# Time mix of a recurrent layer: another order on ScalarE and in the load queue, the first v in quarters, and products of ones on TensorE

## The chip, the core and the metric

The program runs on one core of one Trainium2 chip. TensorE does matrix products, VectorE and ScalarE elementwise work, GpSimd slower elementwise work, and SyncE (SP) issues most DMA transfers. The metric is the device time of one execution in microseconds; before the change it was 2184.74 us, the median of three runs (2184.62 to 2191.27).

## The reference

Five stages follow one another on x of shape 8 x 256 x 512: a recurrent time mix, a channel mix, self-attention, cross-attention and an MLP. The change lies in the first. Its core, per batch:

```python
xa = _ln(x, ln1_w, ln1_b)
sx = concatenate([state[:, i0 + 1][:, None], xa[:, :-1]], axis=1) - xa
t = tanh((xa + sx * maa_x) @ maa_w1).reshape(B, L, 5, -1)
m = einsum('blfd,fdc->blfc', t, maa_w2)             # mw, mk, mv, mr, mg
xw = xa + sx * (maa_w + mw)                          # and xk, xv, xr, xg
w = exp(-exp(time_decay + tanh(xw @ decay_w1) @ decay_w2))
r, k, v = xr @ Wr.T, xk @ Wk.T, xv @ Wv.T;  g = silu(xg @ Wg.T)
def step(s, inp):                                    # per head, 16 x 16 state
    a = k_l[..., :, None] * v_l[..., None, :]
    return a + w_l[..., None] * s, einsum('bhs,bhst->bht', r_l, faaaa * a + s)
y = group_norm(outs) * gn_w + gn_b
x = x + y * g @ Wo.T
```

## The kernel before

`time_mix` keeps channels on the 128 partitions (4 channel tiles of 128) and the 256 positions along them. The recurrence runs on VectorE as a scan along positions. For that each batch has 8 units: a unit is half of a channel tile's values, 8 state columns, each row spread over 16 partitions. v is stored to memory (`v_rows`, L407) and read back spread out, 1 MB a unit (`load_unit`, L412 to L419), into a ring of 4 buffers. GpSimd multiplies a unit by k (`unit_kv`, L673), VectorE scans it with the decays (L565) and multiplies by r (`unit_read`, L572), TensorE sums it into y (L923), and then its buffer is free for the unit four later.

Beside the units of batch n, in the same step, run the projections of batch n + 1, the group norm and output of batch n - 1, and the layer norm of batch n + 2. What runs beside which unit is written out by hand: every engine has `start`, `step` and `finish`, and each engine works strictly in its written order, held by semaphores. The steps are 0 to 7 (`over_four_stages`); 1 to 4 are two turns of a loop, the others unrolled.

Five mixes a batch (v, k, w for the decay, r, g) go one after another: TensorE makes the mixer product (L875), VectorE multiplies it by the shift (`mix`, L505) and adds xa (`add`, L510), TensorE projects it. The decay takes two products: a hidden one of 64 rows (`decay_hidden`, L892), a tanh on ScalarE (`decay_tanh`, L719), a second product (L899), then an exponential (L725) and `widen` (L731), which gives the scan its decays. One PSUM tile, `ps_proj`, is used by all projections, so r may start only when ScalarE has read the decay out of it. In VectorE's order, the mix j of the next batch stands beside unit j + 1; unit 1 also has the statistics of x two batches ahead (L142), unit 6 the bonus product r times k (L522).

On SP the order is, in a step: x of n + 2 (waits for nothing late), the first state of n + 1, the residual of n - 1 (which waits until the result before it has left `res`), the units 3 to 7 (each waits for its buffer), v of n + 1 stored, its landing awaited, the units 0 to 2 of n + 1. On ScalarE the four scalings of the group norm (`norm_scale`, L777) wait for VectorE, and the decay's tanh stands behind them. In the start TensorE runs 18 products of ones (`WARM`) before its first real work.

Of the kernel before, what the change touches and what calls it, by code (L numbers as in the profile page):

```python
# [10 lines left out]
P = 128  # L11
B = 8
L = 256
C = 512
CT = C // P
# [10 lines left out]
TQ = 4  # L26
QR = P // TQ
LQ = L // TQ
WARM = 18
UNITS = 8  # L30
UW = S // 2
RING = 4
# [216 lines left out]
def time_mix(nc, held, x_in, x_out, first_state, v_rows, weights):  # L249

    with ExitStack() as ctx:
# [61 lines left out]
        x_loaded = sem("x_loaded", 16)  # L313
        res_loaded = sem("res_loaded", 16)
        s0_loaded = sem("s0_loaded", 16)
        v_stored = sem("v_stored", 16 * TQ, 1)
        unit_loaded = [sem(f"unit{r}_loaded", 16 * UNITS // RING) for r in range(RING)]
        x_stored = sem("x_stored", 16, 1)
# [6 lines left out]
        mix_acted = sem("mix_acted", 1)  # L325
        mix_ps = sem("mix_ps", 5, 1)
        mix_scaled = sem("mix_scaled", 5, 1)
        mix_added = sem("mix_added", 5, 1)
# [46 lines left out]
        ORDER = ["maa_v", "maa_k", "maa_w", "maa_r", "maa_g"]  # L375
        V, K, W, R, G = range(1, 6)
        SLOT = [0, 1, 0, 1, 2]
        ln.normed_done.ahead = 2

        block = ctx.enter_context(nc.Block())  # L380

        @block.sync
        def _(sp):
            grant(sp, [x_stored, v_stored])
            sp.dma_start(x[0][:, :, :], x_in[0, :, :].rearrange("(t p) c -> p t c", p=P)).then_inc(x_loaded.sem, 16)
            loads = [(vecs, "time_vecs"), (fixed, "fixed"), (prev, "prev1"), (w_mix1, "maa_w1"), (w_mix2, "maa_w2")]
            for tile, name in loads:
                sp.dma_start(tile[:, :, :], weights[name]).then_inc(first_in.sem, 16)

            def load_x(n, par):  # L390
# [12 lines left out]

            def store_v(n, par):
                sp.wait_ge(proj_out.sem, proj_out.at(n, V))
                for j in range(TQ):
                    sp.dma_start(v_rows[par].rearrange("(c q j) l -> j q c l", q=QR, j=TQ)[j],  # L407
                                 vT[j * QR:(j + 1) * QR, :, 0:L]).then_inc(v_stored.sem, 16)
                sp.wait_ge(v_stored.sem, v_stored.all(n))
                sp.sem_inc(passed.sem, 1)  # L410

            def load_unit(n, par, u):  # L412

                sp.wait_ge(unit_summed.sem, unit_summed.at(n, u + 1 - RING))
# [12 lines left out]
            def start():  # L427
                sp.dma_start(w_proj["v"][:, :, :], weights["Wv"]).then_inc(wv_in.sem, 16)
                load_s0(0, 0)
                load_x(1, 1)  # L430
                for tile, name in [(w_proj["k"], "Wk"), (w_dec1, "decay_w1"), (w_proj["r"], "Wr")]:
                    sp.dma_start(tile[:, :, :], weights[name]).then_inc(proj_in.sem, 16)
                sp.dma_start(w_dec2[:, :], weights["decay_w2"]).then_inc(proj_in.sem, 16)
                for tile, name in [(w_proj["g"], "Wg"), (pick, "pick"), (head_sum, "head_sum"), (w_proj["o"], "Wo"),
                                   (head_out, "head_out")]:
                    sp.dma_start(tile[:, :, :], weights[name]).then_inc(weights_in.sem, 16)
                store_v(0, 0)
                for u in range(RING - 1):
                    load_unit(0, 0, u)

            def step(n, par, prev_batch, next_batch, second_next):
                if second_next:
                    load_x(n + 2, par)
                if next_batch:
                    load_s0(n + 1, 1 - par)
                if prev_batch:
                    load_residual(n - 1)
                for u in range(RING - 1, UNITS):
# [12 lines left out]
        @block.vector  # L461
        def _(dve):
# [43 lines left out]
                   .then_inc(mix_scaled.sem, 1)  # L506

            def add(n, j):
                dve.wait_ge(mix_scaled.sem, mix_scaled.at(n, j + 1))
                dve.tensor_tensor(mixed[SLOT[j]][:, :, :], mixed[SLOT[j]][:, :, :], xa[:, :, 1:L + 1], ALU.add)\  # L510
                   .then_inc(mix_added.sem, 1)
# [176 lines left out]
        def _(act):  # L688
# [13 lines left out]
            def v_out(n, par):  # L702
# [3 lines left out]
                act.wait_ge(read_out.sem, read_out.all(n - 2))  # L706
                act.activation(vT[:, :, 1:L + 1], ps_proj[:, :, :], ACT.Copy).then_inc(proj_out.sem, 1)

            def k_out(n, par):
                act.wait_ge(proj_ps.sem, proj_ps.at(n, K))  # L710
                act.activation(kT[par][:, :, 1:L + 1], ps_proj[:, :, :], ACT.Copy).then_inc(proj_out.sem, 1)
# [72 lines left out]
            def start():  # L784
# [2 lines left out]
                for part in range(2):  # L787
                    turned_out(0, part)
                mix_tanh(0)
                v_out(0, 0)  # L790
                k_out(0, 0)
                decay_tanh(0)
                decay(0)
# [7 lines left out]
            def step(n, par, prev_batch, next_batch, second_next):  # L801
# [14 lines left out]
                widen(n, 2)  # L816
                if next_batch:
                    k_out(n + 1, 1 - par)
                if prev_batch:
                    norm_scale(n - 1)  # L820
                if next_batch:
                    decay_tanh(n + 1)
                if second_next:
                    ln.scalar_normalise(act, n + 2, par)
                widen(n, 3)
# [25 lines left out]
        def _(pe):  # L851
# [25 lines left out]
                r.then_inc(mix_ps.sem, 1)  # L877

            def project(n, j, f):
                pe.wait_ge(mix_added.sem, mix_added.at(n, j + 1))  # L880
# [5 lines left out]
                r.then_inc(proj_ps.sem, 1)  # L886

            def decay_hidden(n):
                pe.wait_ge(mix_added.sem, mix_added.at(n, W))
                pe.wait_ge(proj_out.sem, proj_out.at(n, K))  # L890
                for c in range(CT):
                    r = pe.matmul(ps_proj[0:DD, 0, :], w_dec1[:, c, :], mixed[SLOT[2]][:, c, :],  # L892
                                  start=c == 0, stop=c == CT - 1)
                r.then_inc(dec_hidden.sem, 1)

            def decay_out(n):
# [54 lines left out]
            def output(n, later, t):  # L951
# [9 lines left out]
                if t == TT - 1:  # L961
                    r.then_inc(out_ps.sem, 1)

            def start():
                pe.wait_ge(warm_set.sem, 1)
                for i in range(WARM):
                    pe.matmul(ps_y[:, i % CT, :], warm[:, 0:P], warm[:, :], start=True, stop=True)
                pe.wait_ge(first_in.sem, 16 * 5)
                for part in range(2):
                    ln.tensor_turn(pe, 0, part)  # L970
                pe.wait_ge(weights_ready.sem, 2)
                hidden(0, False)
                mixer(0, 0)
                mixer(0, 1)
                pe.wait_ge(wv_centred.sem, 1)
                project(0, 0, "v")
                mixer(0, 2)
                pe.wait_ge(proj_in.sem, 16 * 4)
                project(0, 1, "k")
# [46 lines left out]
                    unit_part(n, par, u)  # L1026

            def finish(n):
                variance(n, 0)
                for i in range(2):  # L1030
                    spread_rstd(n, i)
                for t in range(TT):
                    output(n, 0, t)

# [1368 lines left out]
```

## Time and profile before

| | us |
|---|---|
| profiled execution, whole | 2187.54 |
| its span | 2185.5 |
| median of three runs | 2184.74 |
| step 0, from its first scan | 87.40 |
| steps 1 to 5 | 87.55, 85.39, 91.00, 85.84, 85.34 |
| step 6 | 82.38 |
| step 7 and what follows, to the next stage's first load | 104.37 |

A step is counted here from its first scan to the next step's. The last row runs from 672.00, the start of step 7's scan, to 776.37.
### The profile page before, as it was taken

What the parts mean: (1) busy time and instruction counts of PE and PEld (TensorE: products, weight loads), DVE (VectorE), ACT (ScalarE), POOL (GpSimd) and SP (SyncE); (2) the same over time, 40 slices, a digit from 0 to 9 for tenths busy, and PEclk for the clock granted to TensorE, in tenths of its full rate; (3) what the DMA queues carried; (4) which work ended last, traced back from release to release, by engine and by line L of the source; (5) the groups of instructions that cost most, each with busy time, mean ns of one, the idle gap of its engine ahead of it and who ended that gap; (6) DMA issues with size and microseconds to landing.
All of it is one profiled execution on the core that took longest, in us unless ns stands there. A gap on an engine that the chain in (4) does not pass through costs nothing. (4 is left out here: it accounts for less than half of the span.)

```text
span 2185.5 us, 36015 instructions
## 1 busy us (share of the span) xinstructions
PE 1924.1 (88%) x12804; PEld 1533.3 (70%) x12804; DVE 1597.2 (73%) x2722; ACT 964.6 (44%) x2335; POOL 486.2 (22%) x238
## 2 busy tenths in 40 slices
PE   8889998999996459959999996799999958999998
PEld 6656666666563248847788885677877747999997
DVE  4897988889888657747777774777877647666664
ACT  1313222322222134437777774676777744222231
POOL 0443443444435300000000010101111012222321
PEclk9989989889898679979999998799999979999999
DMA  5454445445544232240000101401210042010000
GB/s 176 113 115 122 120 120 129 111 115 127 119 132 117 57 109 87 77 138 30 30 30 29 49 20 42 140 26 53 79 44 34 20 131 80 22 36 19 19 20 20
DMA packets 67331, 167.08 MB, mean 76 GB/s; under 512 B 9392, under 2 KB 25008, under 8 KB 58352
## 3 DMA queue, kind: packets, MB, share of 16 engines
q1 hardware_dynamic: 62832, 156.93, 25.5%
q10 hardware_dynamic: 4352, 8.39, 1.0%
q8 instruction: 68, 1.11, 0.2%
q14 instruction: 79, 0.65, 0.1%
HBM read 140.14 MB, written 25.17 MB: 76 GB/s over the span
## 5 line engine op out<-in xcount | busy, mean ns | idle before, releaser
L673 POOL TENSOR_TENSOR tm_unit<-tm_unit,tm_kT 128x2040 f32<-128x2040 f32 x64 | 269.5, 4210 | 437.2 <-DVE tm_unit L572 239.9
L565 DVE TENSOR_TENSOR_SCAN tm_unit<-tm_wide,tm_unit 128x512 f32<-128x512 f32 x256 | 291.6, 1199 | 8.1 <-POOL tm_unit L673 3.9
L1722 ACT ACTIVATE ca_prob<-ca_low,ca_low_min 128x256 f32<-128x256 f32 x256 | 127.0, 498 | 83.9 <-DVE ca_low_min L1528 76.9
L1722 ACT ACTIVATE sa_prob<-sa_low,sa_low_min 128x256 f32<-128x256 f32 x256 | 127.0, 497 | 82.5 <-DVE sa_low_min L1528 80.5
L244 PE MATMUL ff_ps_hid<-ff_lnT_hi,ff_w_hi 128*128 128x256 f32 x512 | 146.5, 286 | 7.2 <-issue 4.4
L572 DVE TENSOR_TENSOR tm_unit<-tm_unit,tm_rT 128x2048 f32<-128x2048 f32 x64 | 150.4, 2350 | 0.1
L1520 DVE TENSOR_TENSOR sa_low<-sa_ps_score,sa_mask_neg 128x512 f32<-128x512 f32 x128 | 82.4, 685 | 91.9 <-PE sa_ps_score L1850 91.7
L246 PE MATMUL ff_ps_hid<-ff_lnT_hi,ff_w_lo 128*128 128x256 f32 x512 | 145.6, 284 | 0.0
L245 PE MATMUL ff_ps_hid<-ff_lnT_lo,ff_w_hi 128*128 128x256 f32 x512 | 145.3, 284 | 0.0
L1520 DVE TENSOR_TENSOR ca_low<-ca_ps_score,ca_mask_neg 128x512 f32<-128x512 f32 x128 | 82.2, 684 | 75.5 <-PE ca_ps_score L1850 75.3
L2164 POOL TENSOR_TENSOR ff_gel<-ff_gel,ff_pre 128x1024 f32<-128x1024 f32 x32 | 77.6, 2424 | 262.5 <-DVE ff_gel L2104 262.5
L923 PE MATMUL tm_ps<-tm_unit,tm_pick 128*32 128x256 f32 x1024 | 80.0, 432 | 45.4 <-DVE tm_unit L572 45.4
L244 PE MATMUL ff_ps_out<-ff_w_hi,ff_hid_hi 128*128 128x512 f32 x256 | 102.5, 400 | 9.2 <-DVE ff_hid_lo L2116 9.2
L505 DVE TENSOR_TENSOR tm_mixed<-tm_ps,tm_shift 128x1024 f32<-128x1024 f32 x40 | 48.7, 1216 | 77.3 <-PE tm_ps L875 77.0
L1528 DVE CUSTOM_DVE_ANT_0 ca_low<-ca_low,ca_mask_add 128x256 f32<-128x256 f32 x256 | 104.1, 461 | 0.0
L244 PEld LDWEIGHTS ff_ps_hid<-ff_lnT_hi,ff_w_hi 128*128 128x128 f32 x512 | 97.9, 191 | 8.8 <-issue 4.8
L875 PE MATMUL tm_ps<-tm_mix_act,tm_w_mix 64*128 64x256 f32 x320 | 92.0, 434 | 11.2 <-ACT tm_mix_act L698 9.9
L245 PE MATMUL ff_ps_out<-ff_w_lo,ff_hid_hi 128*128 128x512 f32 x256 | 101.6, 397 | 0.0
L246 PE MATMUL ff_ps_out<-ff_w_hi,ff_hid_lo 128*128 128x512 f32 x256 | 101.6, 397 | 0.0
L1528 DVE CUSTOM_DVE_ANT_0 sa_low<-sa_low,sa_mask_add 128x256 f32<-128x256 f32 x256 | 101.3, 450 | 0.0
L245 PEld LDWEIGHTS ff_ps_hid<-ff_lnT_lo,ff_w_hi 128*128 128x128 f32 x512 | 98.2, 192 | 1.0
L246 PEld LDWEIGHTS ff_ps_hid<-ff_lnT_hi,ff_w_lo 128*128 128x128 f32 x512 | 97.7, 191 | 0.0
(315 smaller groups left out, 5411.3 us busy)
## 6 DMA issues: line engine op xcount, KB each, us to landing
tm_unit<-v_rows SPq DMA_DIRECT2D x64, 1024.0 KB
ff_stage<-in_w SPq DMA_DIRECT2D x16, 512.0 KB, 4.8
tm_x<-in_x SPq DMA_DIRECT2D x8, 512.0 KB, 16.3
v_rows<-tm_vT SPq DMA_DIRECT2D x32, 128.0 KB, 3.3
tm_res<-in_x SPq DMA_DIRECT2D x8, 512.0 KB, 4.0
x_stage<-tm_res ACTq DMA_DIRECT2D x8, 512.0 KB, 8.2
cm_x<-x_stage SPq DMA_DIRECT2D x8, 512.0 KB
cm_res<-x_stage SPq DMA_DIRECT2D x8, 512.0 KB
```

Of the source, the lines that this page charges most:

```text
L244: pe.matmul(out, a[0], b[0], start=start, stop=False)
L245: pe.matmul(out, a[0], b[1], start=False, stop=False)
L246: return pe.matmul(out, a[1], b[0], start=False, stop=stop)
L565: r = dve.tensor_tensor_scan(buf[:, i, :], decays, buf[:, i, :], 0.0, ALU.mult, ALU.add)
L572: dve.tensor_tensor(buf[:, :, :], buf[:, :, :], rT[par][:, c, :].unsqueeze(1).broadcast_to([P, UW, L]), ALU.mult)\
L673: pool.tensor_tensor(buf[:, :, 1:L], buf[:, :, 1:L], kT[par][:, c, 1:L].unsqueeze(1).broadcast_to([P, UW, L - 1]), ALU.mult)\
L875: r = pe.matmul(ps_mix[:, c, :], w_mix2[rows, f // 2, c * P:(c + 1) * P], mix_act[rows, f // 2, :], start=True, stop=True)
L923: r = pe.matmul(ps_y[j * QR:(j + 1) * QR, c, :], pick[:, quad, :], unit[u % RING][:, s, :], start=quad == 0, stop=False)
L1520: dve.tensor_tensor(low[h % LIVE][:, :, :], ps_score[h % 2][:, :, :], mask_neg[m][:, :, :], ALU.mult)\
L1528: r = dve.tensor_tensor_reduce(low[h % LIVE][:, t, :], low[h % LIVE][:, t, :], mask_add[m][:, t, :], 1.0, 3.0e38, ALU.add, ALU.min, low_mi ...
L1722: r = act.activation(prob[h % LIVE][:, t, :], low[h % LIVE][:, t, :], ACT.Exp, bias=low_min[h % LIVE][:, t:t + 1], scale=-1.0, accum_out=r ...
L2164: pool.tensor_tensor(gel[g % 2][:, :, :], gel[g % 2][:, :, :], pre[g % 2][:, :, :], ALU.mult)\
```

## The change

1. ScalarE: `decay_tanh` comes ahead of `norm_scale`.
2. The decay's mix is no longer added on VectorE. TensorE takes the hidden product of the mix and then that of xa, with the same weights, into the same place: eight products instead of four. `mix_added` counts four a batch.
3. SP: in a step, unit 3 goes ahead of x and the first state, unit 4 ahead of the residual.
4. First batch: v is projected, read out, stored and awaited one channel tile at a time, with two units loaded behind the first tile and one behind the second.
5. TensorE: 22 products of ones instead of 18 at the very start, and more (`keep_warm`) between the first transposes, products and mixers and between the products of the finish.

```diff
-WARM = 18
+WARM = 22
...
-                store_v(0, 0)
-                for u in range(RING - 1):
-                    load_unit(0, 0, u)
+                for c in range(CT):
+                    if c < CT - 1:
+                        sp.wait_ge(first_v_out.sem, c + 1)
+                    else:
+                        sp.wait_ge(proj_out.sem, proj_out.at(0, V))
+                    for j in range(TQ):
+                        rows = v_rows[0].rearrange("(c q j) l -> c j q l", c=CT, j=TQ)[c, j]
+                        sp.dma_start(rows, vT[j * QR:(j + 1) * QR, c, 0:L]).then_inc(first_v_stored.sem, 16)
+                    sp.wait_ge(first_v_stored.sem, 16 * TQ * (c + 1))
+                    for u in range(2 * c, min(2 * c + 2, RING - 1)):
+                        load_unit(0, 0, u)
+                sp.sem_inc(v_stored.sem, v_stored.per)
...
             def add(n, j):
+                if j == 2:
+                    return
...
+            def first_v(par):
+                for c in range(CT):
...
+                    source = ps_proj if c % 2 == 0 else ps_y
+                    act.activation(vT[:, c, 1:L + 1], source[:, c, :], ACT.Copy)\
+                       .then_inc((proj_out if c == CT - 1 else first_v_out).sem, 1)
...
             def decay_hidden(n):
-                pe.wait_ge(mix_added.sem, mix_added.at(n, W))
+                pe.wait_ge(mix_scaled.sem, mix_scaled.at(n, W))
                 pe.wait_ge(proj_out.sem, proj_out.at(n, K))
                 for c in range(CT):
-                    r = pe.matmul(ps_proj[0:DD, 0, :], w_dec1[:, c, :], mixed[SLOT[2]][:, c, :],
-                                  start=c == 0, stop=c == CT - 1)
+                    pe.matmul(ps_proj[0:DD, 0, :], w_dec1[:, c, :], mixed[SLOT[2]][:, c, :], start=c == 0, stop=False)
+                    r = pe.matmul(ps_proj[0:DD, 0, :], w_dec1[:, c, :], xa[:, c, 1:L + 1], start=False, stop=c == CT - 1)
...
+            def keep_warm(count):
+                for i in range(count):
+                    pe.matmul(ps_y[:, i % CT, :], warm[:, 0:P], warm[:, :], start=True, stop=True)
...
                 for part in range(2):
                     ln.tensor_turn(pe, 0, part)
+                    keep_warm(2)
                 pe.wait_ge(weights_ready.sem, 2)
                 hidden(0, False)
+                keep_warm(4)
                 mixer(0, 0)
+                keep_warm(4)
                 mixer(0, 1)
                 pe.wait_ge(wv_centred.sem, 1)
-                project(0, 0, "v")
+                first_v()
...
             def finish(n):
+                pe.wait_ge(y_copied.sem, y_copied.all(n))
+                keep_warm(3)
                 variance(n, 0)
+                keep_warm(8)
                 for i in range(2):
                     spread_rstd(n, i)
+                    keep_warm(1)
+                keep_warm(6)
```

SP's queue at the head of step 5, before: x, the first state and the residual stand ahead of the units (`tm_unit3` is unit 3 or 7 of a batch, by its ring buffer).

```order
L395 DMA tm_x1<-in_x 128x2x512
L401 DMA tm_s0_0<-in_ctx 128x4x16
L424 DMA tm_res<-in_x 128x2x512
L418 DMA tm_unit3<-v_rows1 128x1x2048
L418 DMA tm_unit0<-v_rows1 128x1x2048
L418 DMA tm_unit1<-v_rows1 128x1x2048
L418 DMA tm_unit2<-v_rows1 128x1x2048
```

The same place after the change.

```order
L422 DMA tm_unit3<-v_rows1 128x1x2048
L399 DMA tm_x1<-in_x 128x2x512
L405 DMA tm_s0_0<-in_ctx 128x4x16
L422 DMA tm_unit0<-v_rows1 128x1x2048
L428 DMA tm_res<-in_x 128x2x512
L422 DMA tm_unit1<-v_rows1 128x1x2048
L422 DMA tm_unit2<-v_rows1 128x1x2048
```

Unit 3 moved past x, the state and the residual, unit 4 past the residual.

ScalarE's order in step 5, before: k's copy, the four scalings of the group norm, the decay's tanh (`tm_dec_act`), the layer norm, the widening, the decay.

```order
L711 ACTIVATE tm_kT0<-tm_ps1 128x4x256
L777 ACTIVATE tm_y_sb<-tm_y_sb,tm_vecs 128x256 x4
L719 ACTIVATE tm_dec_act<-tm_ps1 64x256
L175 ACTIVATE tm_ln_normed<-tm_x1,tm_ln_offset,tm_ln_rstd 128x512 x2
L731 ACTIVATE tm_wide<-tm_decay_e 128x2x255
L725 ACTIVATE tm_decay_e<-tm_ps1,tm_vecs 128x256 x4
```

After the change.

```order
L738 ACTIVATE tm_kT0<-tm_ps1 128x4x256
L746 ACTIVATE tm_dec_act<-tm_ps1 64x256
L804 ACTIVATE tm_y_sb<-tm_y_sb,tm_vecs 128x256 x4
L175 ACTIVATE tm_ln_normed<-tm_x1,tm_ln_offset,tm_ln_rstd 128x512 x2
L758 ACTIVATE tm_wide<-tm_decay_e 128x2x255
L752 ACTIVATE tm_decay_e<-tm_ps1,tm_vecs 128x256 x4
```

The tanh and the scalings changed places; the decay itself stays behind the widening.

## Rows read from the trace of the kernel before

**Rows 1.** Busy time by stretch: us, then each engine's busy time, TensorE's clock, DMA

```profile
154.50:589.62 435.12, 405.61 (x2156) 276.85 (x2148) 385.75 (x337) 119.91 (x205) 185.58 (x81) 0.91 0.50 120
...
589.62:672.00 82.38, 77.65 (x426) 52.63 (x420) 75.75 (x63) 20.19 (x33) 35.73 (x17) 0.94 0.47 124
```

**Rows 2.** VectorE's timeline, batch step 5: start, length, engine, line, operation, idle before

```profile
518.92 1.28 DVE L142 BATCH_NORM_STATS2 tm_ln_stats<-tm_x 128x6 f32<-128x512 f32 x2
...
528.83 4.33 DVE L510 TENSOR_TENSOR tm_mixed<-tm_mixed,tm_xa 128x1024 f32<-128x1024 f32 x1
...
565.54 1.23 DVE L505 TENSOR_TENSOR tm_mixed<-tm_ps,tm_shift 128x1024 f32<-128x1024 f32 x1 [5.14 <-PE tm_ps L875]
```

**Rows 3.** Groups of instructions by line: busy us, mean ns, idle before

```profile
L510 DVE TENSOR_TENSOR tm_mixed<-tm_mixed,tm_xa 128x1024 f32<-128x1024 f32 x40 | 62.6, 1564 | 1.4
```

**Rows 4.** One line's instructions: duration in ns, shortest, median, longest

```profile
L510 DVE TENSOR_TENSOR tm_mixed<-tm_mixed,tm_xa x40: 1224/1225/5390, 31.1 to 650.4; 128x1024 f32<-128x1024 f32 x40
```

**Rows 5.** Timeline, batch step 2, around the decay products

```profile
289.20 1.94 PE L892 MATMUL tm_ps<-tm_mixed,tm_w_dec 128*64 128x256 f32 x8
...
291.90 2.08 ACT L777 ACTIVATE tm_y_sb<-tm_y_sb,tm_vecs 128x256 f32<-128x256 f32 x4 [6.18 <-DVE tm_y_sb L582]
...
293.88 0.36 ACT L719 ACTIVATE tm_dec_act<-tm_ps 64x256 f32<-64x256 f32 x1
...
294.30 3.78 PE L899 MATMUL tm_ps<-tm_dec_act,tm_w_dec 64*128 64x256 f32 x8 [3.15 <-ACT tm_dec_act L719]
...
303.57 8.80 PE L884 MATMUL tm_ps<-tm_mixed,tm_w_r 128*128 128x256 f32 x32
```

**Rows 6.** Timeline, batch step 0, around the decay products

```profile
122.03 1.99 PE L899 MATMUL tm_ps<-tm_dec_act,tm_w_dec 64*128 64x256 f32 x8 [0.47 <-ACT tm_dec_act L719]
...
131.66 9.41 PE L884 MATMUL tm_ps<-tm_mixed,tm_w_r 128*128 128x256 f32 x32 [3.92 <-DVE tm_mixed L510]
...
142.16 1.22 DVE L522 TENSOR_TENSOR tm_rkf<-tm_kT,tm_rT 128x1024 f32<-128x1024 f32 x1 [3.94 <-ACT tm_rT L715]
```

**Rows 7.** GpSimd's timeline: products on unit 3, unit 4, batch steps 4 and 5

```profile
442.90 3.81 POOL L673 TENSOR_TENSOR tm_unit<-tm_unit,tm_kT 128x2040 f32<-128x2040 f32 x1 [12.18 <-DMA tm_unit<-v_rows]
...
451.44 3.81 POOL L673 TENSOR_TENSOR tm_unit<-tm_unit,tm_kT 128x2040 f32<-128x2040 f32 x1 [3.59 <-DMA tm_unit<-v_rows]
...
528.27 3.81 POOL L673 TENSOR_TENSOR tm_unit<-tm_unit,tm_kT 128x2040 f32<-128x2040 f32 x1 [12.02 <-DMA tm_unit<-v_rows]
...
537.75 3.81 POOL L673 TENSOR_TENSOR tm_unit<-tm_unit,tm_kT 128x2040 f32<-128x2040 f32 x1 [4.53 <-DMA tm_unit<-v_rows]
```

**Rows 8.** SyncE's queue, timeline, batch step 5

```profile
498.18 0.40 SPq L395 DMA_DIRECT2D tm_x<-in_x  x1
...
514.67 0.37 SPq L424 DMA_DIRECT2D tm_res<-in_x  x1
```

**Rows 9.** DMA issues of the time mix: count, size, median us to landing

```profile
tm_x<-in_x SPq DMA_DIRECT2D x8, 512.0 KB, 16.3
...
tm_res<-in_x SPq DMA_DIRECT2D x7, 512.0 KB, 4.1
```

**Rows 10.** Busy time by stretch, in the start

```profile
30.40:37.20 6.80, 6.06 (x14) 4.40 (x15) 4.12 (x4) 0.00 (x0) 0.00 (x0) 0.50 0.00 0
```

**Rows 11.** Timeline, the start: warm-up products, and VectorE's shift

```profile
1.68 10.41 PE L967 MATMUL tm_ps<-tm_warm 128*128 128x256 f32 x36 [1.68 <-DVE tm_warm L464]
...
72.48 3.32 DVE L492 TENSOR_TENSOR tm_shift<-tm_xa 128x1024 f32<-128x1024 f32 x1 [0.81 <-ACT tm_xa L206]
```

**Rows 12.** Timeline, last batch step and what follows it

```profile
696.64 4.57 DVE L565 TENSOR_TENSOR_SCAN tm_unit<-tm_wide,tm_unit 128x512 f32<-128x512 f32 x4 [3.90 <-POOL tm_unit L673]
...
751.38 2.07 PE L948 MATMUL tm_ps_turn<-tm_rstd_quarters,tm_head_out 128*128 128x256 f32 x4 [2.64 <-ACT tm_rstd_quarters L765]
...
760.45 5.59 PE L958 MATMUL tm_ps<-tm_w_o,tm_yg 128*128 128x512 f32 x8 [4.14 <-DVE tm_yg L588]
...
766.74 3.60 PE L958 MATMUL tm_ps<-tm_w_o,tm_yg 128*128 128x512 f32 x8
```

More of the change, by code:

```diff
@@ L315, in time_mix @@
         s0_loaded = sem("s0_loaded", 16)
+        first_v_ps = sem("first_v_ps", 0)
+        first_v_out = sem("first_v_out", 0)
+        first_v_stored = sem("first_v_stored", 0)
         v_stored = sem("v_stored", 16 * TQ, 1)
@@ L327, in time_mix @@
         mix_scaled = sem("mix_scaled", 5, 1)
-        mix_added = sem("mix_added", 5, 1)
+        mix_added = sem("mix_added", 4, 1)
         dec_hidden = sem("dec_hidden", 1)
@@ L377, in time_mix @@
         SLOT = [0, 1, 0, 1, 2]
+        ADDED = [1, 2, None, 3, 4]
         ln.normed_done.ahead = 2
@@ L436, in start @@
                     sp.dma_start(tile[:, :, :], weights[name]).then_inc(weights_in.sem, 16)
[L437 to L439 removed]
+                for c in range(CT):
[10 more added lines that the diff above has]
+                sp.sem_inc(v_stored.sem, v_stored.per)
             def step(n, par, prev_batch, next_batch, second_next):
+                load_unit(n, par, RING - 1)
                 if second_next:
@@ L445, in step @@
                     load_s0(n + 1, 1 - par)
+                load_unit(n, par, RING)
                 if prev_batch:
                     load_residual(n - 1)
-                for u in range(RING - 1, UNITS):
+                for u in range(RING + 1, UNITS):
                     load_unit(n, par, u)
@@ L707, in v_out @@
                 act.activation(vT[:, :, 1:L + 1], ps_proj[:, :, :], ACT.Copy).then_inc(proj_out.sem, 1)
+            def first_v(par):
+                for c in range(CT):
+                    if c < CT - 1:
+                        act.wait_ge(first_v_ps.sem, c + 1)
+                    else:
+                        act.wait_ge(proj_ps.sem, proj_ps.at(0, V))
+                    source = ps_proj if c % 2 == 0 else ps_y
+                    act.activation(vT[:, c, 1:L + 1], source[:, c, :], ACT.Copy)\
+                       .then_inc((proj_out if c == CT - 1 else first_v_out).sem, 1)
             def k_out(n, par):
@@ L789, in start @@
                 mix_tanh(0)
-                v_out(0, 0)
+                first_v(0)
                 k_out(0, 0)
@@ L818, in step @@
                     k_out(n + 1, 1 - par)
+                if next_batch:
+                    decay_tanh(n + 1)
                 if prev_batch:
                     norm_scale(n - 1)
-                if next_batch:
-                    decay_tanh(n + 1)
                 if second_next:
@@ L879, in project @@
             def project(n, j, f):
-                pe.wait_ge(mix_added.sem, mix_added.at(n, j + 1))
+                pe.wait_ge(mix_added.sem, mix_added.at(n, ADDED[j]))
                 pe.wait_ge(proj_out.sem, proj_out.at(n, j))
@@ L886, in project, with first_v @@
                 r.then_inc(proj_ps.sem, 1)
+            def first_v():
+                pe.wait_ge(mix_added.sem, mix_added.at(0, ADDED[0]))
+                pe.wait_ge(proj_out.sem, proj_out.at(0, 0))
+                for m in range(CT):
+                    out = ps_proj[:, m, :] if m % 2 == 0 else ps_y[:, m, :]
+                    for c in range(CT):
+                        r = pe.matmul(out, w_proj["v"][:, c, m * P:(m + 1) * P], mixed[SLOT[0]][:, c, :],
+                                      start=c == 0, stop=c == CT - 1)
+                    r.then_inc((proj_ps if m == CT - 1 else first_v_ps).sem, 1)
             def decay_hidden(n):
-                pe.wait_ge(mix_added.sem, mix_added.at(n, W))
+                pe.wait_ge(mix_scaled.sem, mix_scaled.at(n, W))
                 pe.wait_ge(proj_out.sem, proj_out.at(n, K))
                 for c in range(CT):
-                    r = pe.matmul(ps_proj[0:DD, 0, :], w_dec1[:, c, :], mixed[SLOT[2]][:, c, :],
-                                  start=c == 0, stop=c == CT - 1)
+                    pe.matmul(ps_proj[0:DD, 0, :], w_dec1[:, c, :], mixed[SLOT[2]][:, c, :], start=c == 0, stop=False)
+                    r = pe.matmul(ps_proj[0:DD, 0, :], w_dec1[:, c, :], xa[:, c, 1:L + 1], start=False, stop=c == CT - 1)
                 r.then_inc(dec_hidden.sem, 1)
@@ L962, in output @@
                     r.then_inc(out_ps.sem, 1)
+            def keep_warm(count):
+                for i in range(count):
+                    pe.matmul(ps_y[:, i % CT, :], warm[:, 0:P], warm[:, :], start=True, stop=True)
             def start():
                 pe.wait_ge(warm_set.sem, 1)
-                for i in range(WARM):
-                    pe.matmul(ps_y[:, i % CT, :], warm[:, 0:P], warm[:, :], start=True, stop=True)
+                keep_warm(WARM)
                 pe.wait_ge(first_in.sem, 16 * 5)
```

## The prediction

> **What bounds the kernel now.** I read the busy times by stretch first, then VectorE's timeline through one batch step, then what TensorE, ScalarE, GpSimd and the DMA queue do where VectorE stops. The change touches the time mix alone; behind it stands a barrier, so what it gains or loses there goes into the time whole. The five batch steps in the middle take 435.12 us, 87.0 each, with VectorE busy 385.75 of them, and the sixth takes 82.38 [rows 1]. So VectorE's chain sets the pace, and its idle places are the price list. Step 5 shows them: its longest stop is 5.14 us at the last mix of the batch, and an add of two on-chip tiles takes 4.33 us [rows 2]. The median add takes 1.23, so over 40 adds 62.6 - 40 x 1.23 = 13.4 us are stretching [rows 3, 4].
>
> The 5.14 us come from ScalarE's order. Decay's first product ends on TensorE about 291.1 us, but its tanh stands behind four scalings that wait 6.18 us for VectorE; it runs at 293.88, TensorE restarts at 294.30 after 3.15 us idle, at half clock (3.78 us for what takes 1.99 elsewhere), and the r projection takes 8.80 [rows 5, 6]. Step 0 has no such scalings and is the control: tanh at once, TensorE idle 0.47 us. Then another stop appears: TensorE idles 3.92 us before r (which waits for ScalarE's decay, behind the widening, behind VectorE's scan), r takes 9.41, and VectorE waits 3.94 us for it at the bonus product [rows 6].
>
> The stretched add begins 0.56 us after GpSimd's product on unit 3, which DMA released late: 528.27 in step 5, after SP had stood until 514.67 before it let the residual and then unit 3 go [rows 2, 7, 8]. When units queue, they come 8.54 us apart in step 4 and 9.48 in step 5 [rows 7].
>
> **The change part by part.**
>
> *ScalarE order.* The tanh comes ahead of the scalings, so the 5.14 us go. The scalings now wait for decay's product, later at most by the 1.94 us that it grows, and the gate that needs them stands behind a scan of 4.57 [rows 12]: free. Next late is r, as in step 0. There the wait was 3.94; steps 1 to 6 have one more VectorE instruction ahead of it (the gate, of the add's size, 1.2), which leaves 2.8, and if TensorE keeps its clock, because its idle time before r shrinks from 3.92 by the 1.94 of the new products, r ends 2.3 earlier and 0.5 remains. Between 0.5 and 2.8 I take 2.0, nearer the row that exists. Net 3.1 us a step.
>
> *The add of the decay mix on TensorE.* Four more products cost 1.94 us a batch at full clock [rows 5]; VectorE loses one add of 1.23. Behind that mix TensorE runs the k projection, a unit's sums and the next mixer, which is as long as what VectorE has left there, so VectorE would come early and wait: I count 0 for the add, with 0 to 1.23 x 6 as bounds, and the 1.94 only where TensorE leads, at the start.
>
> *Load order on SP.* Unit 3 now goes ahead of x and of the first state, unit 4 ahead of the residual. Unit 3 no longer stands behind the residual's wait (514.67), so it lands before VectorE has read unit 1, which GpSimd waits for anyway: GpSimd's product then lies beside a scan, and the stretching of the add goes: 3.1 us in step 5. Of the 13.4 the longest add, 5.39 at the start [rows 4], holds 4.2; the other 9.2 are three adds like that of step 5, two of them (6.2) in steps 1 to 5 and one (3.1) in step 6.
>
> The Trainium skill, "SBUF — State Buffer", section "SBUF: two separate sides", says that VectorE with two SBUF inputs and a GpSimd instruction that reads SBUF exclude each other for a whole instruction. The trace agrees: GpSimd's product ends at 532.08, the add at 533.16, one undisturbed add later. By that rule the whole 3.1 us go when unit 3 is early; were it only a slowing by the DMA traffic, which stays, none would.
>
> The price is x. In step 5 it was issued at 498.18 [rows 8]; now only when TensorE has summed the batch's last unit, and behind 1 MB more. Before, x took 16.3 us to land (median) where the residual, the same 512 KB into an emptier queue, took 4.1 [rows 9]: loads wait behind units. So x came about 514.5 and was wanted at 518.92; one unit later is 514.5 + 9.48 = 524.0, a wait of 5.1 us at the batch's statistics. Behind that wait on VectorE stand the read of unit 1, thus TensorE's sum, the free buffer for unit 5, and GpSimd's unit 3.
>
> The skill's "DMA: Bandwidth & Descriptors", section "Queues, rings and completion order", speaks against the change here: each DMA engine takes its work in ring order. By that rule the 5.1 us are real in all five steps that load an x; by a free sharing of the engines x would land in time and they would be 0. The 16.3 against 4.1 agrees with it.
>
> It is not simply added, because the load chain then paces the step. Its work in a batch: 8 units at 8.54 to 9.48, 68.3 to 75.8 us, and four transfers of 512 KB (x, residual, result, v). From the residual's issue to unit 3's use are 13.6 us, 4.1 more than a unit, so one such transfer holds the units up for at most 4.1; by bytes it is half a unit over what the landing times suggest to be twice the engines, an estimate of 2.4. Sum 77.9 to 85.4, middle 81.6. VectorE's chain: 87.0 - 3.1 - 6.2/5 = 82.7. The two are so close that each sometimes waits for the other, so I take 83.0: 4.0 us a step, 20 in five steps. Bounds: 79.5 (37 us) to 86.5 (2.5 us).
>
> *Step 6 and step 7.* Step 6 loads no x: 82.38 - 3.1 - 3.1 of stretching = 76.2; I take 78, since x's 2 us of load work are gone and the other loads are not, a gain of 4.4 (2 to 6). In step 7 VectorE stops twice for 3.90 us on a late unit (one of the two rows is shown) [rows 12]; with unit 3 ahead of the residual I take half back, 4 (0 to 7.8).
>
> *First v by tiles.* v's first quarter leaves TensorE before the other three, and units 0 and 1 are asked for at once. But the second tile's store is issued behind these two units and SP waits for it, so two units' time, 19 us, passes before unit 2, and unit 3 and x come hardly sooner than before; and what then holds VectorE is the shift at 72.48, released by ScalarE and not by a unit [rows 11]. Value 0, bounds -3 to +3.
>
> *Products of ones.* They keep TensorE's clock at its high level where it fell: 6.8 us at half clock (1.2 of 2.4 GHz) in the start, all of it mixer and v [rows 10], give 3.4 back. Four more warm-up products at 0.58 each (10.41 for 18) lengthen the warm-up by 2.3 [rows 11]; part of that lies in the wait for the normalised x, and I count 1.0. The shift's 3.32 is stretched too; I count half of the 2.1, 1.0. With the 1.94 of the decay, 3.4 + 1.0 - 1.0 - 1.94 = 1.5 (-2 to +4). At the end the spread runs 2.07 where half of that is enough, twice, and the first half of the output 5.59 against 3.60 for the second [rows 12]: 4.1, less 1.1 for products that outlast their wait: +3 (0 to 4).
>
> Sum: 20 + 4.4 + 4 + 0 + 1.5 + 3 = 32.9 us. The profiled execution took 2187.5 (span 2185.5 and 2.0 around it): 2154.6. The median of the runs is 2.8 below that execution, so I forecast 2152.
>
> **The rivals.**
>
> *The load chain takes over.* Units at 9.48 and whole hand-overs make a step 86.5, with VectorE waiting 5 us at the statistics. For it: steps in which every unit is released by DMA. Against: the 8.54. Gain 2.5 + 4.4 + 2 + 3 + 1 = 13: 2172.
>
> *Slower: x behind unit 3.* Place: the statistics in unit 1 of steps 1 to 5. Price: 5.1 us each, not given back later if the load chain, held up by v's landing and late buffers, needs more than 87.0. It decides when a step takes more than 87.0 + 13/5 = 89.6, the 13 being what the other places give. At 92, 25 - 13 = 12 us slower: 2197. Against: in step 5 the units already ran back to back and the step still took 85.3.
>
> *The wait only moves.* r comes late by all of step 0's 3.94, and the clock falls before r as there. Net 1.2 instead of 3.1 in six steps, 11 us less: 2163. For it: step 0 is the only row of that order.
>
> *More than counted.* Units at 8.5 and VectorE without its add: steps at 79.5, step 7 whole: 37 + 6 + 7.8 + 4 = 55: 2130.
>
> **How the numbers follow.** My forecast, 2142 to 2160, has 0.42; the wait that moves 0.20 (2157 to 2168), the load chain 0.20 (2163 to 2182), more than counted 0.12, slower 0.06. 0.3%, 6.6 us, is what a measurement of this kernel can tell from none. The load chain's case reaches into that with a third of its chance: same 0.07; faster 0.87; slower 0.06. The range 2133 to 2174 leaves out half of the case below, the upper part of the load chain's and the slower one.
>
> **What would show it.** Right: the decay's second product less than 1 us after its first, and the last mix's wait under 1 us in steps 1 to 6; a new wait of 0.5 to 3 us at the bonus product; no add over 2 us in steps 4 to 6; a new wait for x before the statistics in steps 1 to 5, 1 to 6 us; steps of 80 to 86; full clock from 17 to 60 us and in the last output. Wrong: no wait for x (then steps come below 80), or x's wait over 6 us with steps above 87; GpSimd's products stretched against the shift or the reads in new places; TensorE at half clock over r in every step.

## The result and the profile after

The change makes the kernel a little faster: 2181.47 us (median of twelve runs) against 2190.27, a ratio of 0.9946 (95% interval 0.9924 to 0.9967). The forecast was 2152, range 2133 to 2174. The direction was right, the size was not: 32.9 us were forecast, the medians lie 8.8 apart, and a second measurement below gives a ratio of 0.9967. The ratio leaves out the two longest of the twelve times, which count as slow since they are over 1.5% above the fastest, and without them the medians lie 11.9 apart. Single times of the new kernel spread from 2157 to 2198, those of the one before from 2181 to 2200. The profiled execution of the new kernel took 2189.28 (span 2187.2), so the table below shows one of its longer ones.

| stretch of the profiled execution | before, us | after, us | gain forecast | gain found |
|---|---|---|---|---|
| start, to the first scan | 67.10 | 64.36 | 1.5 | 2.7 |
| step 0 | 87.40 | 89.32 | 0 | -1.9 |
| steps 1 to 5 | 435.12 | 443.08 | 20 | -8.0 |
| step 6 | 82.38 | 79.72 | 4.4 | 2.7 |
| step 7, to its last scan | 65.25 | 62.48 | 4 | 2.8 |
| the rest of the time mix | 39.12 | 36.54 | 3 | 2.6 |

The last row ends at the next stage's first load, which moved from 776.37 to 775.50. So every stretch stayed within its forecast bounds but those with a late x, steps 0 to 5. The four later stages took 1411.7 us instead of 1409.1.

The same stretches by engine (us, then the busy time of TensorE, its weight loads, VectorE, ScalarE and GpSimd, TensorE's clock, DMA), as in [rows 1]:

```profile
0.00:64.36 64.36, 61.25 (x264) 47.40 (x265) 31.27 (x48) 15.28 (x29) 11.48 (x8) 1.00 0.55 174
...
153.68:596.76 443.08, 406.15 (x2196) 277.84 (x2188) 369.92 (x332) 120.10 (x205) 173.68 (x81) 0.93 0.50 119
596.76:676.48 79.72, 76.05 (x436) 52.24 (x428) 72.18 (x62) 20.21 (x33) 33.31 (x17) 0.98 0.48 124
...
738.96:775.50 36.54, 27.77 (x144) 15.65 (x142) 10.00 (x10) 8.81 (x14) 0.00 (x0) 0.98 0.13 43
```

In steps 1 to 5 VectorE is busy for 15.8 us less than in [rows 1] and idle for 23.8 us more (73.2 instead of 49.4). Of the 15.8, five adds are 6.1 and the stretching 9.7. What it waited for there, before:

```profile
DVE tm_mixed L505 <- PE tm_ps L875: 40.9, 16, 6.6
DVE tm_now L529 <- PE tm_ps_turn L913: 5.7, 5, 1.4
...
DVE tm_rkf L522 <- ACT tm_rT L715: 0.5, 1, 0.5
```

and after (us, times, longest):

```profile
DVE tm_mixed L520 <- PE tm_ps L902: 37.2, 16, 4.0
DVE tm_ln_stats L142 <- DMA tm_x<-in_x: 17.7, 5, 5.3
DVE tm_rkf L539 <- ACT tm_rT L742: 9.3, 5, 3.3
DVE tm_now L546 <- PE tm_ps_turn L951: 6.9, 5, 1.4
```

The waits for x are new, those at the bonus product grew by 8.8, and the waits at the mixes fell by 3.7 only. Step 4 shows how these hang together (start, length, engine, line; in brackets the idle time before and what ended it), the answer to [rows 2, 5 and 8]:

```profile
419.12 4.56 DVE L582 TENSOR_TENSOR_SCAN tm_unit<-tm_wide,tm_unit 128x512 f32<-128x512 f32 x4
...
438.43 1.29 DVE L142 BATCH_NORM_STATS2 tm_ln_stats<-tm_x 128x6 f32<-128x512 f32 x2 [4.58 <-DMA tm_x<-in_x]
...
448.57 1.23 DVE L520 TENSOR_TENSOR tm_mixed<-tm_ps,tm_shift 128x1024 f32<-128x1024 f32 x1 [1.79 <-PE tm_ps L902]
...
460.96 1.23 DVE L520 TENSOR_TENSOR tm_mixed<-tm_ps,tm_shift 128x1024 f32<-128x1024 f32 x1 [2.83 <-PE tm_ps L902]
...
472.48 1.22 DVE L520 TENSOR_TENSOR tm_mixed<-tm_ps,tm_shift 128x1024 f32<-128x1024 f32 x1 [2.63 <-PE tm_ps L902]
...
482.52 1.23 DVE L520 TENSOR_TENSOR tm_mixed<-tm_ps,tm_shift 128x1024 f32<-128x1024 f32 x1
...
496.11 1.22 DVE L539 TENSOR_TENSOR tm_rkf<-tm_kT,tm_rT 128x1024 f32<-128x1024 f32 x1 [3.29 <-ACT tm_rT L742]
...
442.36 1.31 PE L961 MATMUL tm_ps<-tm_unit,tm_pick 128*32 128x256 f32 x16 [3.45 <-DVE tm_unit L589]
...
444.75 3.78 PE L902 MATMUL tm_ps<-tm_mix_act,tm_w_mix 64*128 64x256 f32 x8
448.46 9.54 PE L911 MATMUL tm_ps<-tm_mixed,tm_w_v 128*128 128x256 f32 x32
...
484.98 10.04 PE L911 MATMUL tm_ps<-tm_mixed,tm_w_r 128*128 128x256 f32 x32 [2.49 <-ACT tm_decay_e L752]
...
420.51 0.40 SPq L399 DMA_DIRECT2D tm_x<-in_x  x1
...
442.38 3.81 POOL L690 TENSOR_TENSOR tm_unit<-tm_unit,tm_kT 128x2040 f32<-128x2040 f32 x1 [10.71 <-DVE tm_unit L589]
```

The last mix (482.52) waits for nothing: the 5.14 us of [rows 2] are gone. But VectorE stops 4.58 us for x at 433.85. Behind it stands the read of unit 1, so TensorE idles for 3.45 us, and its granted clock is 0.56, close to the lower of its two levels, in the stretch that follows:

```profile
442.36:448.46 6.10, 6.10 (x26) 3.42 (x26) 4.42 (x4) 1.35 (x2) 3.95 (x2) 0.56 0.49 118
```

v's mixer and projection take 3.78 and 9.54 us. TensorE then leads: VectorE waits at the second, third and fourth mix. Last, TensorE idles 2.49 us before r, which takes 10.04. GpSimd's product at 442.38 was released by VectorE's read, not by its load as in [rows 7]. So it was in most places of steps 1 to 5. Before (us, times, longest):

```profile
POOL tm_unit L673 <- DVE tm_unit L572: 155.7, 24, 13.4
POOL tm_unit L673 <- DMA tm_unit<-v_rows: 96.8, 17, 12.2
```

and after:

```profile
POOL tm_unit L690 <- DVE tm_unit L589: 247.1, 36, 12.4
POOL tm_unit L690 <- DMA tm_unit<-v_rows: 24.8, 5, 5.8
```

The loads hardly pace the steps any more.

x took 17.2 us to land (median of eight, 16.3 in [rows 9]), as it did before; in steps 1 to 5 it is issued later.

Step 3 is the exception: VectorE waits only 0.20 us for x there, since it had lost time before. The step opens the loop's second turn. TensorE's branch back takes 3.47 us (3.4 to 5.0 in every kernel here), TensorE idles 2.18 us, and VectorE stops at the first mix, ahead of the statistics (the branch's row gives count, then ns: shortest, median, longest):

```profile
L102 PEldq COMPARE_BRANCH  x2: 83/1775/3467, 333.3 to 509.3; - x2
...
337.06 1.02 PE L886 MATMUL tm_ps_turn<-tm_xa,tm_w_mix 128*128 128x256 f32 x2 [2.18 <-issue]
...
350.39 1.23 DVE L520 TENSOR_TENSOR tm_mixed<-tm_ps,tm_shift 128x1024 f32<-128x1024 f32 x1 [3.98 <-PE tm_ps L902]
...
353.07 1.29 DVE L142 BATCH_NORM_STATS2 tm_ln_stats<-tm_x 128x6 f32<-128x512 f32 x2 [0.20 <-DMA tm_x<-in_x]
```

### The profile page after: what moved, and what is told of

The parts are those of the page before. It is cut to its first block and busy times, and to the rows that moved or that the text cites. A ratio compares the mean times of both kernels' runs of the same rounds, so it can differ in the third digit from the quotient of the medians.

```text
span 2187.2 us, 36299 instructions
## 1 busy us (share of the span) xinstructions
PE 1940.9 (89%) x12938; PEld 1549.1 (71%) x12938; DVE 1577.0 (72%) x2714; ACT 965.5 (44%) x2338; POOL 477.2 (22%) x238
## 5 line engine op out<-in xcount | busy, mean ns | idle before, releaser
L1569 DVE TENSOR_TENSOR sa_low<-sa_ps_score,sa_mask_neg 128x512 f32<-128x512 f32 x128 | 82.4, 686 | 89.6 <-PE sa_ps_score L1899 89.5
L902 PE MATMUL tm_ps<-tm_mix_act,tm_w_mix 64*128 64x256 f32 x320 | 86.6, 415 | 8.2 <-ACT tm_mix_act L715 8.1
## 6 DMA issues: line engine op xcount, KB each, us to landing
tm_x<-in_x SPq DMA_DIRECT2D x8, 512.0 KB, 17.2
x_stage<-tm_res ACTq DMA_DIRECT2D x8, 512.0 KB, 15.8
```

Source lines behind the costliest of these rows:

```text
L902: r = pe.matmul(ps_mix[:, c, :], w_mix2[rows, f // 2, c * P:(c + 1) * P], mix_act[rows, f // 2, :], start=True, stop=True)
L1569: dve.tensor_tensor(low[h % LIVE][:, :, :], ps_score[h % 2][:, :, :], mask_neg[m][:, :, :], ALU.mult)\
```

## The experiments

**x first again.** In the changed kernel, x and the state go ahead of unit 3.

```diff
+                if second_next:
+                    load_x(n + 2, par)
+                if next_batch:
+                    load_s0(n + 1, 1 - par)
                 load_unit(n, par, RING - 1)
-                if second_next:
-                    load_x(n + 2, par)
-                if next_batch:
-                    load_s0(n + 1, 1 - par)
                 load_unit(n, par, RING)
```

> The changed kernel with one thing undone: x and the first state go ahead of unit 3 again, unit 3 and unit 4 stay ahead of the residual. Theory X (the late x took the gain): the waits at the batch's statistics (25.1 us over seven batches) go, TensorE no longer idles for unit 1's sum (14.1 us in steps 1 to 5) and keeps its clock for v; steps 1 to 5 come to 82 to 84 us each instead of 88.6, the whole to some 2160, 0.985 to 0.988 of the kernel before. Theory T (TensorE's own work became the bound, x only shows in a place where VectorE would wait for the mixers anyway): the waits at the mixes grow by what x gives back, and the time stays within 5 us of the changed kernel, 0.993 to 0.997.

Measured: 2149.16 us, 0.9832 (0.9808 to 0.9857), beyond theory X. Steps 1 to 5:

```profile
150.44:561.52 411.08, 387.23 (x2196) 267.05 (x2188) 369.47 (x331) 120.12 (x205) 174.01 (x81) 0.97 0.52 128
```

VectorE's work is the same as with x late (369.92), the steps are 82.2 us each, TensorE is busy 18.9 us less for the same products. x was issued at 307.35, ahead of the scan of its step at 313.1. Its late place costs 443.08 - 411.08 = 32.0 us in these five steps (29.3 by the changed kernel's second profile, below).

**The new load order alone**, in the kernel before (the lines of part 3 of the change).

> The kernel before with the new load order alone. Theory X: the wait for x (about 5 us a step) costs more than the early unit 3 gives back (the stretched adds, about 2 us a step), and what stands after it adds TensorE's idle time: 10 to 25 us slower than the kernel before, 1.005 to 1.011. Theory T: both are small beside TensorE's own stop before the decay, which stays: within 0.3% of the kernel before.

Measured: 2189.60, 1.0016 (0.9997 to 1.0034), the time that theory T gave, but not for its reason, since neither effect is small. VectorE waited 18.8 us for x in steps 1 to 5, which came to 441.07, and its adds took 52.6 us in all instead of the 62.6 of [rows 3]. The order by itself is worth nothing.

**The tanh alone**, in the kernel before (part 1).

> The kernel before with the tanh ahead of the four scalings alone. Theory X: the wait at the last mix goes (5.1 us a step) and r's wait takes 2 of it: 3 us in six steps, 0.991 to 0.993 of the kernel before. Theory T: TensorE loses its idle time of 3 us and its half clock, and since it is the bound the whole of 5 us and more comes through: 0.985 or below; or, if r's wait and the clock's fall only move behind the exponential, 0.997 to 1.0.

Measured: 2175.51, 0.9952 (0.9936 to 0.9969). Steps 1 to 5 came to 420.83, 14.3 less than before; 15.5 were forecast for them. The bonus product waited 1.93 to 3.46 us in each of these steps, where 2.0 was forecast. That is theory X's mechanism with less than its number: the whole gained some 10 us, where theory X had 15 to 20.

**The add back on VectorE**, in the changed kernel.

```diff
             def add(n, j):
-                if j == 2:
-                    return
...
-                    pe.matmul(ps_proj[0:DD, 0, :], w_dec1[:, c, :], mixed[SLOT[2]][:, c, :], start=c == 0, stop=False)
-                    r = pe.matmul(ps_proj[0:DD, 0, :], w_dec1[:, c, :], xa[:, c, 1:L + 1], start=False, stop=c == CT - 1)
+                    r = pe.matmul(ps_proj[0:DD, 0, :], w_dec1[:, c, :], mixed[SLOT[2]][:, c, :],
+                                  start=c == 0, stop=c == CT - 1)
```

> The changed kernel with the decay's add on VectorE again and four products instead of eight. Theory X: no change, within 3 us of the changed kernel (0.994 to 0.996 of the one before), since VectorE waits behind that mix in either case. Theory T: TensorE has 1.74 us less to do in every batch where VectorE waits for it, 8 to 14 us faster than the changed kernel, 0.988 to 0.991 of the kernel before.

Measured: 2187.14, 1.0011 (0.9993 to 1.0030), slower than either theory had it. But its time mix ended at 761.1, 14 us sooner than in the changed kernel's profile, with x late as before but v at full clock (no pass over 483 ns; 795 in the changed kernel's); the later stages, whose code is the same, took 1421 us. The waits for x were 3.6 to 4.5 us in four of steps 1 to 5, which came to 428.23. So a late x costs less where the clock stays up. Whether the add or chance kept it up, one profile can't tell, so this run said little on the add, and raised the question of what lengthens the later stages.

**Products of ones while TensorE waits for x**, x late.

```diff
+                    if second_next and u == 1:
+                        pe.wait_ge(mix_scaled.sem, mix_scaled.at(n + 1, 1))
+                        for i in range(6):
+                            pe.matmul(ps_mix[:, i % CT, :], warm[:, 0:P], warm[:, :], start=True, stop=True)
                     unit_part(n, par, u)
```

> The changed kernel, with six products of ones (3.5 us) into the mixers' PSUM tile ahead of unit 1's sum, where TensorE waits for VectorE, which waits for x; x stays late. Theory C (the late x costs through TensorE's clock: idle for 2.7 to 3.5 us at unit 1's sum, then half clock through v's mixer and projection): v's mixer takes 1.99 us and its projection 7.2 instead of 3.78 and 8.6 to 9.5, the waits at the next two mixes fall below 1 us, the wait for x itself stays at 4 to 5; 3 to 4 us in each step whose clock fell, 10 to 20 us in all, 0.985 to 0.990 of the kernel before. Theory S (the stop of VectorE for x is the loss itself, and TensorE would only wait longer elsewhere): within 4 us of the changed kernel, 0.993 to 0.997.

Measured: 2185.76, 0.9991 (0.9974 to 1.0007). Not faster in all; in the time mix it is. Step 4, around the wait:

```profile
432.66 2.75 PE L1073 MATMUL tm_ps<-tm_warm 128*128 128x256 f32 x12
435.34 1.07 PE L961 MATMUL tm_ps<-tm_unit,tm_pick 128*32 128x256 f32 x16
...
436.97 1.99 PE L902 MATMUL tm_ps<-tm_mix_act,tm_w_mix 64*128 64x256 f32 x8
438.89 7.17 PE L911 MATMUL tm_ps<-tm_mixed,tm_w_v 128*128 128x256 f32 x32
```

v is back at 1.99 and 7.17, and steps 1 to 5 take 431.42. But self-attention took 425.8 us instead of 409.9.

**The changed kernel once more**, for a second profile.

> The changed kernel itself once more, for a second profile, since its single times lie 40 us apart. Theory C: the time mix differs from the first profile's 775.5 us by more than 3 us, and the difference lies in the steps whose granted clock differs behind unit 1's sum. Theory S: the same waits for x and the same step times within 1 us each.

Measured: 2178.78, 0.9967 (0.9941 to 0.9993). The time mix took 767.4 instead of 775.5, steps 1 to 5 92.06, 83.55, 87.19, 86.90 and 90.69 (440.39). Same order of instructions, about the same waits for x in all (22.2 us in steps 0 to 5, 22.8 in the first profile), but where the clock fell differs from run to run: theory C.

**The decay ahead of the widening**, on top of x first. Two decay buffers let ScalarE compute the next batch's decay before it waits for VectorE's scan.

```diff
-        decay_e = sb("decay_e", [P, CT, L])
+        decay_e = [sb(f"decay_e{i}", [P, CT, L]) for i in range(2)]
...
-                act.wait_ge(wide_done.sem, wide_done.all(n - 1))
+                act.wait_ge(wide_done.sem, wide_done.all(n - 2))
...
-                widen(n, 3)
                 if next_batch:
-                    decay(n + 1)
+                    decay(n + 1, 1 - par)
+                widen(n, 3, par)
+                if next_batch:
                     r_out(n + 1, 1 - par)
```

> The kernel with x first (0.983 of the one before), with two buffers for the decays, so that ScalarE computes the decay ahead of the widening that waits for VectorE's scan. If r is late because its PSUM tile is freed late and the clock falls in that gap (2.5 us): the wait at the bonus product, 16.0 us over all batches, falls to under 5, and 8 to 12 us go: 0.977 to 0.980. If TensorE's amount of work sets the steps: the wait reappears at the mixes, 0.982 to 0.984.

Measured: 2127.05, 0.9727 (0.9702 to 0.9752), better than expected and faster than both kernels. Step 2, by ScalarE, TensorE and VectorE:

```profile
281.77 1.54 ACT L752 ACTIVATE tm_decay_e<-tm_ps,tm_vecs 128x256 f32<-128x256 f32 x4
283.54 0.60 ACT L758 ACTIVATE tm_wide<-tm_decay_e 128x510 f32<-128x510 f32 x1 [0.24 <-DVE tm_unit L582]
...
283.45 7.14 PE L912 MATMUL tm_ps<-tm_mixed,tm_w_r 128*128 128x256 f32 x32
...
293.70 1.30 DVE L539 TENSOR_TENSOR tm_rkf<-tm_kT,tm_rT 128x1024 f32<-128x1024 f32 x1
```

Steps 1 to 5, as a stretch:

```profile
147.31:544.07 396.76, 381.03 (x2192) 262.56 (x2188) 370.40 (x331) 119.45 (x205) 179.00 (x81) 0.99 0.52 132
```

r starts without a gap and takes 7.14 us; the bonus product waits for nothing in any step; the clock is at 0.99, and steps 1 to 5 take 79.4 each.

**The add back, with x first** (the fourth run's edit on the first run's kernel).

> The kernel with x first, with the decay's add on VectorE again and four products instead of eight: the part of the change on the add, without the late x around it. If TensorE paces the stretch from v to the decay (VectorE waits 2.63 us at the fourth mix in every step): the 1.74 us come out there, 6 to 10 us faster than with x first, 0.979 to 0.981. If it falls together with VectorE's own 1.23 us, no difference, 0.982 to 0.985. If the add on TensorE also keeps its clock up, slower: 0.986 or more.

Measured: 2162.19, 0.9894 (0.9867 to 0.9922). The time mix took 737.5 against 736.6 with x first; cross-attention took 433.7 instead of 423.3. A queue that loads instructions shows a difference too (packets, MB, share of 16 engines). With x first:

```profile
q8 instruction: 68, 1.11, 0.2%
```

and with the add back as well:

```profile
q8 instruction: 86, 1.41, 0.3%
```

**The same, with TensorE's program as long as before**: 17 warm-up products and 29 small ones instead of 22.

```diff
+                for i in range(29):
+                    pe.matmul(ps_y[0:32, i % CT, 0:64], warm[:, 0:32], warm[:, 0:64], start=True, stop=True)
```

> x first and the add on VectorE again, as in the eighth run, with 24 very small products more in the warm-up, so that TensorE's program before the later stages is as long as with x first. In the eighth run the time mix ended within 1 us of the kernel with x first, but cross-attention, whose code is the same, took 433.7 instead of 423.3 us, and the instruction queue moved 1.41 instead of 1.11 MB. Theory I (the length of TensorE's program decides how often a later loop's code is loaded again): 1.11 MB, cross-attention at 418 to 425, the whole within 4 us of x first, 0.981 to 0.985. Theory A (the add on VectorE itself costs it): 0.988 or more, 1.41 MB or not.

Measured: 2156.08, 0.9858 (0.9834 to 0.9882):

```profile
q8 instruction: 68, 1.11, 0.2%
```

The instruction loads are back and most of cross-attention's time with them (426.20), as theory I has it; the whole is a little outside its 4 us and not clear of x first. Steps 1 to 5 took 413.94 with the add on VectorE (413.80 in the eighth run) and 411.08 without.

**The fifth run at the changed kernel's length**: three products of 512 columns ahead of the sum, eleven in the warm-up.

> The fifth run's products of ones ahead of unit 1's sum, x late, as three products of 512 columns, and the warm-up as eleven such, so that TensorE's program has the changed kernel's length. Theory C with theory I: the time mix stays at 755 to 762 us (the changed kernel's two profiles: 775.5 and 767.5), self-attention goes back from 425.8 to 408 to 412, and now the whole shows it: 8 to 16 us faster than the changed kernel, 0.987 to 0.991 of the one before. Theory S: 0.993 to 0.997.

Measured: 2174.39, 0.9949 (0.9927 to 0.9972): the whole does not show it and lies where theory S had it. Self-attention is back at 406.2, steps 1 to 5 are down to 427.88; but step 0 took 91.41 and the time mix 764.7.

**Without the split of the first v**, x first (the lines of part 4 taken back).

> x first, with the first v projected, stored and awaited whole, as before the change. If the split is worth nothing, as predicted: first scan and first step together within 2 us of x first (64.70 + 85.74). If the earlier units help: 3 to 6 us later there, and 0.985 to 0.987 in all instead of 0.983.

Measured: 2144.73, 0.9825 (0.9796 to 0.9854). First scan at 63.07, step 0 86.20, together 149.27 against 150.44; steps 1 to 5 took 411.20. The split is worth nothing.

**Without the products of ones** behind the warm-up and in the finish, x first.

> x first, without the products of ones behind the warm-up and in the finish (the warm-up as long as before the change, small products keep the program's length). As predicted: the first scan 1.5 to 3 us later than 64.70, from the last scan's start to the next stage 39 us instead of 36.5, together 4 to 6 us slower than x first, 0.985 to 0.987. If TensorE's clock there decides nothing: 0.982 to 0.984.

Measured: 2163.47, 0.9876 (0.9831 to 0.9920). First scan at 68.89, 4.2 later than 64.70; from the last scan to the next stage 40.0 instead of 36.5. Step 0, step 1 and step 7 were longer as well (by 3.5, 3.0 and 7.3), which the edit does not explain by itself. Step 7 took 56.0 to 60.8 us in the other runs with x first and the old decay order, so part of its 7.3 is scatter. The direction is as predicted, the whole is not clear of x first.

## Why the prediction was wrong

*Where it failed.* The step is "It is not simply added, because the load chain then paces the step", and the 83.0 us taken from it. The wait itself was worked out well: 5.1 forecast, 3.8 to 5.3 found in steps 1, 2, 4 and 5, and 0.2 in step 3. But it was set beside VectorE's chain as if the longer of the two counted. In fact both x's issue and its use hang on VectorE: unit 3's buffer is free when TensorE has summed the batch's last unit, so x goes out 1.4 us after the step's first scan (420.51 against 419.12), takes some 17 us, and is wanted 14.7 us after that scan (433.85). That difference is paid again in each of these steps, unless VectorE comes late by itself, as in step 3. The load chain, which was to hide it, released GpSimd only 5 times in steps 1 to 5, 17 times before. The Trainium skill, "DMA: Bandwidth & Descriptors", section "Queues, rings and completion order", says that each DMA engine takes descriptors in the order of its ring. The trace agrees: behind a unit x took 17.2 us, where the residual in an emptier queue took 4.1 [rows 9]. The prediction drew the wait from it, and its sum did not follow. Without the late x VectorE's chain is what was said: 82.7 forecast, 82.2 with x first.

*What the wait cost beyond itself* was left out. VectorE's 17.7 us are somewhat more than half of the 32.0. TensorE waits behind it and falls to half clock; with products of ones there, and x as late, steps 1 to 5 took 431.42 and 427.88 instead of 443.08 and 440.39. In the fourth run, with x as late but v at full clock, they took 428.23. So some 9 to 15 us of these steps are the clock's, as a difference between single profiles; of the whole time the tenth run gained 4 us at most, not clear of the noise. That part differs from run to run, and with it go the step times of the two profiles. That it makes the whole spread of the single times is likely, not shown: only one execution of each run has a trace.

*Step 0* loads an x as well and paid 5.12 us; the forecast counted five steps.

*ScalarE's order* was right: no wait at the last mix, 2.0 forecast at the bonus product, 0.4 to 3.3 found in steps 1 to 6, and 14.3 us for the tanh alone in steps 1 to 5 against 15.5. The rival "the wait only moves" describes r in steps 1 and 4 (2.4 to 2.5 us idle, then 10.1 and 10.0 us); in the other three r took 7.1 to 8.7 after a gap of the same length. The seventh run shows what it costs: 411.08 - 396.76 = 14.3 us in steps 1 to 5.

*Stretching* was right in kind: VectorE shed 9.7 us of it in steps 1 to 5, 6.2 were forecast, and no add there is stretched any more. It went whole, while the DMA traffic stayed (share 0.50 in both kernels). The Trainium skill, "SBUF — State Buffer", section "SBUF: two separate sides", says that VectorE with two SBUF inputs and a GpSimd instruction that reads SBUF shut each other out for a whole instruction. The trace agrees: no add in steps 0 to 6 takes over 1.23 us. In step 7 the late unit is gone, but three reads were stretched to 4.15 to 5.21 us; 2.8 remain of the 4.

*The add on TensorE*, counted at 0, is near it: with x first it gives 2.8 us in steps 1 to 5, inside its bounds, and nothing that is clear in the whole. The fourth mix waits 2.63 us where the add was, as forecast (early, then waiting). *First v*: 0, right. *Products of ones*: right in sign. For both ends 4.5 was forecast, less the decay's 1.94 at the start, and 5.3 found; the last run, which leaves the decay as it is, gives 7.7, where the same sum without the 1.94 is 6.4.

*The slower rival* had what happened, a wait that is not given back, with its turning point at 89.6 us a step; the steps came to 88.6 and 88.1. But it laid that to a load chain that needs more than 87.0, which the loads did not show, and it was given 0.06, since the load chain was thought to give the wait back.

## What to carry to other kernels

Ask of a load that is moved back what releases its issue and what releases its use: where both hang on the same engine, its lateness is paid round after round, and here no other load that came sooner hid it. Where two engines are nearly equally busy, as here, a stop of one can cost the other's clock too. And one more edit, two buffers for the decays, gave more than the whole change (2149.16 to 2127.05): look for what frees a tile that the busiest engines share.

## What was not expected of the hardware

Adding or removing 24 products of the time mix made a later, untouched stage longer: cross-attention 430.0 and 433.7 us (fourth and eighth run), self-attention 425.8 (fifth). In just these three runs the instruction queue moved 86 or 87 packets, 1.41 to 1.43 MB; in all others 68 or 69, with cross-attention at 417.8 to 426.2 and self-attention at 406.1 to 412.9. Small products that restore the program's length took it back. The branch that closes the stage's loop shows the place. In cross-attention, with x first and in the eighth run (three branches, ns: shortest, median, longest; the last leaves the loop):

```profile
L91 PEldq COMPARE_BRANCH  x3: 76/208/214, 1486.2 to 1677.7; - x3
```

```profile
L91 PEldq COMPARE_BRANCH  x3: 83/3997/4218, 1485.0 to 1686.9; - x3
```

From 1480 to 1683 us, which is nearly the loop's second and third turn, the instruction queue moved nothing with x first, and in the eighth run:

```profile
q8 instruction: 18, 0.29, 0.7%
```

The fourth run has the same in cross-attention, the fifth in self-attention, and no other run in either. The Trainium skill, "Runtime: NRT & Kernel Launch", section "Instruction fetch mechanics", says that an engine's instructions come in blocks of 16 KiB, and that a taken branch to a block outside the window that is held waits for a transfer. The trace agrees: 18 packets make 0.29 MB, 16 KB each, and two branches take 4.0 and 4.2 us instead of 0.2. Why the loop is held at one length and not at the other is not shown. The two kernels compared above both moved 68 packets. So times of kernels whose TensorE programs differ in length have to be compared stage by stage.
